# Routed experts: the gated hidden features are transposed by VectorE in 32x32 blocks, two tiles an iteration, and y is weighed by ScalarE

## The chip, the cores and the metric

The kernel runs on one core of a Trainium2 chip. The metric is the time of one execution on the device, in microseconds (us). Five engines run their own instruction streams and meet at semaphores: TensorE (PE in the rows; its weight loads are PEld), VectorE (DVE), ScalarE (ACT), GpSimd (POOL), which here also issues the indirect DMAs, and SyncE (SP), which issues plain DMAs.

## The reference, cut to what matters

A small language-model block over 4096 tokens of 256 features: embeddings, one attention layer, and a mixture-of-experts layer. Only the last concerns the change. Each token chooses 4 of 8 experts; a shared expert is added too.

```python
gate = jnp.einsum('bsd,ed->bse', x, Wg) + routing_bias
_, top_idx = jax.lax.top_k(gate, K)                      # K = 4 of E = 8
...
out = _swiglu(x, Ws1, Ws2, Ws3)                          # the shared expert
h1 = jnp.einsum('bsd,ehd->ebsh', x, W1)                  # D = 256, H = 682
h2 = jnp.einsum('bsd,ehd->ebsh', x, W2)
eo = jnp.einsum('ebsh,edh->ebsd', jax.nn.sigmoid(h1) * h1 * h2, W3)
out = out + jnp.einsum('ebsd,bse->bsd', eo, weights)
```

Everything is float32.

## The kernel before, in words

`build` runs four stages one after the other: `embed_and_project`, `attend`, `route_and_share` (router, shared expert, and the lists of which token goes to which expert), and `experts`, the routed experts. The change is in `experts` alone; the stages ahead of it are untouched.

`experts` works through a list of NTILES = 135 tiles. A tile n is 128 token slots of one expert. Its expert number and its place in the slot table are read from small lists at run time (`expert_of`, `tile_of`: a value is loaded from SBUF into a register of the engine's sequencer). For one tile:

- **gather** (POOL, L1964 and L1965): the 128 token rows are gathered from `xn_scratch` into `xs`, by the indices in `gidx`. `xs` and `gidx` have one buffer each.
- **tokens_in** (DVE, L2058): writes `gidx` for a later tile from the table `slots`.
- **rows_T** (PE, L1998, two transposes into `pX`; then ACT, L2104, which copies `pX` to `xT`).
- **up** (PE, L2004): four matmuls into `pH` (first factor) and four into `pV` (second factor). Each float32 matmul leaves two MATMUL records, so x8 in the trace.
- **silu_of** (ACT, L2109): `sl` = Silu(`pH`). **hidden_of** (DVE, L2072): `g` = `sl` * `pV`, 128 tokens by 682 features.
- **hidden_T** (PE, L2013): six transposes of `g`, 114 features each, into `pT`. **features** copies `pT` to `hT`: four of the six by ACT (L2114), two by DVE (L2077).
- **down_of** (PE, L2021): six matmuls of `hT` with W3 into `pD` (x12 in the trace).
- **tokens_out** (DVE, L2064 and L2066): the scatter indices `sidx` and the routing weights `wcol`. **weighed** (DVE, L2083): `y` = `pD` * `wcol`.
- **add** (POOL, L1972 and L1973): an indirect DMA adds `y` into `sum_scratch`; POOL waits until it has landed before it goes on.

The order on each engine is written by hand. With `it` the loop's counter:

- PE, `step(it+1, it)`: up to `pH` of tile it+1, hidden_T of it, rows_T of it+2, up to `pV` of it+1, down_of it.
- DVE: features(it), tokens_in(it+3), hidden_of(it+1), tokens_out(it), weighed(it).
- ACT: silu_of(it+1), features(it), rows_T(it+2).
- POOL: gather(it+3), add(it).

So rows_T(it+3), in the next step of PE, needs gather(it+3) landed, which needs tokens_in(it+3) of DVE, and may start only after rows_T(it+2) has read `xs`.

`wait(engine, n, signal, k)` waits until the signal has been raised k times for tile n; with k = 0 it waits for the signal of tile n-1.

Of the kernel before, what the change touches and what calls it, by code (L numbers as in the profile page):

```python
# [5 lines left out]
P = 128  # L6
# [3 lines left out]
ALU = mybir.AluOpType  # L10
ACT = mybir.ActivationFunctionType
X = mybir.AxisListType.X
DS = bass.ds

B, T, D = 16, 256, 256
# [16 lines left out]
E1, HF, HT, NHT = 9, 682, 114, 6  # L32
NE, TOPK = 8, 4
NTE = NT
NTILES = TOPK * NT + NE - 1
# [30 lines left out]
def wait(eng, it, signal, k):  # L66

    eng.wait_ge(signal.sem, signal.at(it, k))  # L68
# [634 lines left out]
def attend(nc, sems, loaded, consts, F_d, tm_d, n_d, x_d, h_d, wo, h2_d):  # L703
# [14 lines left out]
    SL = NP2 * NCH  # L718
    HH = 2
    with ExitStack() as ctx:  # L720
# [8 lines left out]
        Fs = sb("Fs", [P, NP2, NG, NA, 2, P])  # L729
        Qb = sb("Qb", [P, NP2, NG, NA, HH, P])  # L730
        Wb = sb("Wb", [P, NP2, NG, NA, 4, HH, CH])
        Fw = sb("Fw", [P, NG, NA, P])
        Fwb = sb("Fwb", [P, NG, NA, 4, HH, CH])
        NPs = sb("NPs", [P, 4, NG, NA, CH])
# [12 lines left out]
        lpA, lpB = sb("lane_prod_A", [P, 2048]), sb("lane_prod_B", [P, 1024])  # L747
        Xb = sb("Xb", [P, NP2, 4, NG, NA, HH, CH])

# [1144 lines left out]
def experts(nc, sems, loaded, consts, before, empty, W12, W3, w_in, tile, expert, xn_d, acc_d, slot_d, out):  # L1894
# [3 lines left out]

    HH = HF // 2
    with ExitStack() as ctx:
        sb, ps = sbufs(nc, ctx), psums(nc, ctx)

# [2 lines left out]
        def sig(name, per=1):  # L1907
            signals.append(Signal(nc, sems, "p5_" + name, per))
            return signals[-1]

        slots = sb("slots", [P, NE * NTE + 1, 2])
        ident5 = sb("ident5", [P, P])
        gidx = sb("gidx", [P, 1], I32)
        sidx = sb("sidx", [P, 1], I32)
        wcol = sb("wcol", [P, 1])
# [1 line left out]
        xs = sb("xs", [P, D])  # L1917
        xT = sb("xT5", [P, KC, P])
        sl = sb("sl5", [P, 2, HH])
        g = sb("g5", [P, NHT * HT])  # L1920
        hT = sb("hT5", [HT, NHT, P])
        y = sb("y5", [P, D])

        pH = ps("pH5", [P, 2, 512])
        pV = ps("pV5", [P, 2, 512])
        pT = ps("pT5", [P, 2, 512])
        pX = ps("pX5", [P, 512])
        pD = ps("pD5", [P, 512])

        g_in, s_in, w_col = sig("g_in"), sig("s_in"), sig("w_col")  # L1930
        gathered = Signal(nc, sems, "p5_gathered", 16, first=0)
        adding = Signal(nc, sems, "p5_adding", 16, first=0)
        added = sig("added")
        moved, carried, xt_p, xt, silu, hidden, up_h, down = [signal.onward(rises) for signal, rises in before]
        up_v, ht_p, ht_a, ht_v, scaled = sig("up_v"), sig("ht_p"), sig("ht_a"), sig("ht_v"), sig("scaled")
        done = sig("done")
        block = ctx.enter_context(nc.Block())

# [49 lines left out]
        @block.tensor  # L1988
        def _(pe):
            mm = nc.tensor.matmul  # L1990
            pe.wait_ge(consts.sem, consts.count(4))
            pe.wait_ge(w_in.sem, w_in.count(16 * 2 * B))

            def rows_T(n):
                pe.wait_ge(gathered.sem, n * 16 + 16)
                wait(pe, n, xt, 0)
                for c in range(KC):
                    last = pe.transpose(pX[:, c * P:(c + 1) * P], xs[:, c * P:(c + 1) * P], ident5[:])  # L1998
                last.then_inc(xt_p.sem, 1)

            def up(n, e, m, bank, signal):
                for i in range(2):
                    for c in range(KC):
                        last = mm(bank[:, i, 0:HH], xT[:, c, :], W12[:, DS(e, 1), c, m, i * HH:(i + 1) * HH].rearrange("p o n -> p (o n)"),  # L2004
                                  start=(c == 0), stop=(c == KC - 1))
                last.then_inc(signal.sem, 1)

            def hidden_T(n):
                wait(pe, n, hidden, 1)
                wait(pe, n, ht_a, 0)  # L2010
                wait(pe, n, ht_v, 0)
                for t in range(NHT):
                    last = pe.transpose(pT[0:HT, t // 4, t % 4 * P:(t % 4 + 1) * P], g[:, t * HT:(t + 1) * HT], ident5[:])  # L2013
                last.then_inc(ht_p.sem, 1)

            def down_of(n, e):
                wait(pe, n, ht_a, 1)
                wait(pe, n, ht_v, 1)
                wait(pe, n, scaled, 0)
                for t in range(NHT):  # L2020
                    last = mm(pD[:, 0:D], hT[:, t, :], W3[:, DS(e, 1), t, :].rearrange("p o n -> p (o n)"), start=(t == 0), stop=(t == NHT - 1))  # L2021
                last.then_inc(down.sem, 1)

            def expert_of(n):
                return pe.value_load(expert[0:1, DS(n, 1)], min_val=0, max_val=NE - 1)

            def step(n, last):
                e = expert_of(n)
                wait(pe, n, xt, 1)
                wait(pe, n, silu, 0)  # L2030
                up(n, e, 0, pH, up_h)
                if last is not None:
                    e_last = expert_of(last)
                    hidden_T(last)
                rows_T(n + 1)
                up(n, e, 1, pV, up_v)
                if last is not None:
                    down_of(last, e_last)

            rows_T(0)  # L2040
            step(0, None)
            with pe.Fori(0, NTILES - 1) as it:
                step(it + 1, it)
            hidden_T(NTILES - 1)
            down_of(NTILES - 1, expert_of(NTILES - 1))

        @block.vector
        def _(dve):
            dve.wait_ge(loaded.sem, loaded.count(16 * 2))
            dve.wait_ge(consts.sem, consts.count(4))  # L2050
            def tile_of(n):
                return dve.value_load(tile[0:1, DS(n, 1)], min_val=0, max_val=NE * NTE)  # L2052

            def tokens_in(n):

                if not isinstance(n, int) or n > 0:
                    dve.wait_ge(gathered.sem, n * 16)
                dve.tensor_copy(gidx[:], slots[:, DS(tile_of(n), 1), 0]).then_inc(g_in.sem, 1)  # L2058

            def tokens_out(n):  # L2060

                wait(dve, n, added, 0)
                t = tile_of(n)
                dve.tensor_copy(sidx[:], slots[:, DS(t, 1), 0]).then_inc(s_in.sem, 1)  # L2064
                wait(dve, n, scaled, 0)
                dve.tensor_copy(wcol[:], slots[:, DS(t, 1), 1]).then_inc(w_col.sem, 1)  # L2066

            def hidden_of(n):
                wait(dve, n, up_v, 1)
                wait(dve, n, silu, 1)  # L2070
                wait(dve, n, ht_p, 0)
                dve.tensor_tensor(g[:, 0:HF].rearrange("p (i n) -> p i n", i=2), sl[:], pV[:, :, 0:HH], ALU.mult).then_inc(hidden.sem, 1)  # L2072

            def features(n):
                wait(dve, n, ht_p, 1)
                wait(dve, n, down, 0)
                dve.tensor_copy(hT[:, 4:NHT, :], pT[0:HT, 1, 0:(NHT - 4) * P].rearrange("p (t n) -> p t n", n=P)).then_inc(ht_v.sem, 1)  # L2077

            def weighed(n):
                wait(dve, n, down, 1)  # L2080
                wait(dve, n, w_col, 1)
                wait(dve, n, added, 0)
                dve.tensor_scalar(y[:], pD[:, 0:D], wcol[:, 0:1], None, ALU.mult).then_inc(scaled.sem, 1)  # L2083

            tokens_in(0)
            tokens_in(1)
            tokens_in(2)
            hidden_of(0)
            with dve.Fori(0, NTILES - 1) as it:
                features(it)  # L2090
                tokens_in(it + 3)
                hidden_of(it + 1)
                tokens_out(it)
                weighed(it)
            tokens_out(NTILES - 1)
            features(NTILES - 1)
            weighed(NTILES - 1)

        @block.scalar
        def _(act):  # L2100
            def rows_T(n):
                wait(act, n, xt_p, 1)
                wait(act, n, up_v, 0)
                act.activation(xT[:].rearrange("p c n -> p (c n)"), pX[:, 0:D], ACT.Copy).then_inc(xt.sem, 1)  # L2104

            def silu_of(n):
                wait(act, n, up_h, 1)
                wait(act, n, hidden, 0)
                act.activation(sl[:], pH[:, :, 0:HH], ACT.Silu).then_inc(silu.sem, 1)  # L2109

            def features(n):
                wait(act, n, ht_p, 1)
                wait(act, n, down, 0)
                act.activation(hT[:, 0:4, :].rearrange("p t n -> p (t n)"), pT[0:HT, 0, :], ACT.Copy).then_inc(ht_a.sem, 1)  # L2114

            load_table(act, True)
            rows_T(0)
            silu_of(0)
            rows_T(1)
            with act.Fori(0, NTILES - 1) as it:  # L2120
                silu_of(it + 1)
                features(it)
                rows_T(it + 2)
            features(NTILES - 1)

# [79 lines left out]
```

## Time and profile before

| | |
|---|---|
| median of 3 runs | 2894.53 us (2890.65 to 2911.34) |
| the profiled execution, its own time | 2911.45 us |
| its span in the trace | 2909.7 us |
| stage `experts` in that span | from about 1781 us to the end |
| PE busy over the span | 88% |
| DVE, ACT, POOL busy over the span | 47%, 31%, 41% |

The span is cut by the page into 40 slices of 72.7 us. The last 15 slices are the routed experts. A row of a timeline gives the start in the span, the duration, the engine, the line, the operation, what is written and read, and in square brackets how long the engine was idle before it and what it waited for. "issue" means that the engine waited for nothing that the profile shows, its own sequencer for example. The ends of matmuls are modelled, and pipelined matmuls overlap, so durations of PE rows add up to a little more than the time they take.

### The profile page before, as it was taken

Reading aid. Unit: us, or ns where it says so; the run is one execution under the profiler, and the core shown is the slowest. Engines: PE = TensorE matmul, PEld = TensorE weight load, DVE = VectorE, ACT = ScalarE, POOL = GpSimd, SP = SyncE. Lnnn points to the kernel's source line nnn. Section 1 sums busy time; section 2 is a strip of 40 time slices with the busy share of each in tenths; the row PEclk is TensorE's granted clock in tenths of the full one; section 3 lists DMA queues with packets and bytes.
Section 4 is the critical chain, followed back from the end, with each engine's and each line's share of the span. In section 5 each row is a group of like instructions: output and inputs, shape, how many; then the busy total and the mean of one; then the engine's idle time right before and its main releaser. Section 6 shows DMA issues by size and latency. Waiting matters only on the chain. (4 is left out here: it accounts for less than half of the span.)

```text
span 2909.7 us, 83473 instructions
## 1 busy us (share of the span) xinstructions
PE 2549.0 (88%) x28894; PEld 2016.6 (69%) x28895; DVE 1372.2 (47%) x3807; ACT 887.7 (31%) x2092; POOL 1181.2 (41%) x1210
## 2 busy tenths in 40 slices
PE   5887764988888888889699997999999999999996
PEld 3555544777767777767578885777777777777774
DVE  3676566766666657665445553222222222222221
ACT  2555431434334334443322331222222222222221
POOL 4455442534444445344234443333333333333332
PEclk8999875988888889897799998999999999999998
DMA  2334337545354545454533331122111111111113
GB/s 49 115 120 130 90 95 136 108 97 117 83 107 101 109 94 113 93 122 83 125 110 96 111 116 53 33 32 32 32 32 32 32 32 32 32 32 32 32 32 81
DMA packets 435403, 225.95 MB, mean 78 GB/s; under 512 B 284955, under 2 KB 417520, under 8 KB 433090
## 3 DMA queue, kind: packets, MB, share of 16 engines
q1 hardware_dynamic: 399618, 180.35, 24.9%
q0 software_dynamic: 35584, 42.43, 9.4%
q8 instruction: 186, 3.05, 0.4%
q14 instruction: 15, 0.12, 0.0%
HBM read 138.94 MB, written 87.95 MB: 78 GB/s over the span
## 5 line engine op out<-in xcount | busy, mean ns | idle before, releaser
L2021 PE MATMUL pD<-W,hT 114*128 x1620 | 374.3, 381 | 6.4 <-DVE hT L2077 6.4
L2021 PEld LDWEIGHTS pD<-W,hT 114*128 114x128 f32 x1620 | 309.5, 191 | 68.1 <-issue 6.7
L2004 PE MATMUL pH<-W,xT 128*128 x1080 | 333.6, 451 | 1.3 <-ACT xT L2104 1.3
L2004 PE MATMUL pV<-W,xT 128*128 x1080 | 332.1, 450 | 0.0
L1446 ACT ACTIVATE Ps<-pS,nm 128x224 f32<-128x224 f32 (+7 forms) x512 | 166.6, 377 | 411.6 <-DVE nm L1291 411.6
L2109 ACT ACTIVATE sl<-pH 128x682 f32<-128x682 f32 x135 | 99.8, 739 | 616.5 <-PE pH L2004 616.5
L2004 PEld LDWEIGHTS pH<-W,xT 128*128 128x128 f32 x1080 | 205.5, 190 | 88.5 <-issue 3.3
L1169 PE MATMUL pS<-KS,Qh 64*64 64x32 f32 (+7 forms) x2048 | 216.7, 322 | 42.4 <-issue 42.0
L2004 PEld LDWEIGHTS pV<-W,xT 128*128 128x128 f32 x1080 | 194.7, 190 | 78.3
L1973 POOL DMA_INDIRECT sum_scratch<-y,sidx x135 | 214.9, 1592 | 70.7 <-issue 70.7
L2077 DVE COPY hT<-pT 114x256 f32<-114x256 f32 x135 | 57.3, 425 | 342.6 <-PE pT L2013 342.6
L2072 DVE TENSOR_TENSOR g<-sl,pV 128x682 f32<-128x682 f32 x135 | 116.9, 866 | 201.6 <-PE pV L2004 201.6
L1169 PEld LDWEIGHTS pS<-KS,Qh 64*64 64x64 f32 x2048 | 135.6, 149 | 79.6 <-issue 75.7
L1964 POOL TENSOR_TENSOR step<-zero 128x1 f32<-128x1 f32 x137 | 26.4, 193 | 389.3 <-DMA sum_scratch<-y,sidx 375.3
L1291 DVE TENSOR_REDUCE nm<-pS 128x2 f32<-128x64 f32 (+7 forms) x256 | 115.7, 452 | 127.3 <-PE pS L1180 125.7
L1686 PE MATMUL pU<-xT,W12s 128*114 128x256 f32 x768 | 171.8, 384 | 0.0
L245 POOL DMA_INDIRECT E<-in_emb,idx x152 | 145.9, 960 | 53.7 <-issue 53.5
L1965 POOL DMA_INDIRECT xs<-xn_scratch,gidx x137 | 136.1, 993 | 69.9 <-issue 68.9
L1171 PE MATMUL pK<-KS,Hb 64*64 64x128 f32 (+6 forms) x1792 | 162.2, 301 | 0.2 <-issue 0.2
L1195 PE MATMUL pT<-ident,Ps 128*128 128x128 f32 (+3 forms) x776 | 145.4, 318 | 14.4 <-issue 12.6
L1686 PEld LDWEIGHTS pU<-xT,W12s 128*114 128x114 f32 x768 | 137.4, 181 | 28.2
L1108 PE MATMUL pA<-Fs,Wb 64*64 64x64 f32 x2080 | 123.1, 246 | 32.0 <-DVE RW L1271 19.8
(274 smaller groups left out, 5217.5 us busy)
## 6 DMA issues: line engine op xcount, KB each, us to landing
heads_scratch<-FT SPq DMA_DIRECT2D x16, 1536.0 KB, 5.1
Fs<-heads_scratch SPq DMA_DIRECT2D x36, 512.0 KB, 5.4
W<-in_w SPq DMA_DIRECT2D x16, 684.0 KB
Fw<-heads_scratch SPq DMA_DIRECT2D x19, 512.0 KB
xt_scratch<-NPs SPq DMA_DIRECT2D x72, 128.0 KB
lane_M<-xt_scratch SPq DMA_DIRECT2D x18, 512.0 KB, 5.4
Qb<-heads_scratch SPq DMA_DIRECT2D x72, 128.0 KB, 4.9
Wb<-heads_scratch SPq DMA_DIRECT2D x72, 128.0 KB, 4.5
```

Source lines behind the costliest of these rows:

```text
L245: pool.indirect_dma_start(out=E[:, a, EO[i]:EO[i] + EW[i]], out_offset=None, in_=emb[i], in_offset=bass.IndirectOffsetOnAxis(ap=idx[:, a, ...
L1108: last = mm(gkq[pair(i), g, :].rearrange("p (b m t) -> p b m t", b=2, m=2), Wb[pair(i), n % 2, g, a, q, :, :], Fs[pair(i), n % 2, g, a, :, ...
L1169: mm(pS[pair(1 - i), b, g % 2, 0:w], Qh[pair(i), e % 2, g, :, :], KS[pair(i), e % 2, g, 0:w], start=(g % 2 == 0), stop=False)
L1171: mm(pK[pair(i), b, g % 2, 0:w], Hb[pair(i), e % 2, g, :, :], KS[pair(i), e % 2, g, 0:w], start=(g % 2 == 0), stop=False)
L1195: last = pe.transpose(pT[0:w, g, :], Ps[:, e % 2, g, P * second:P * second + w], ident3[:])
L1446: last = act.activation(Ps[:, e % 2, g, 0:CH * (c + 1)], pS[:, b, g % 2, 0:CH * (c + 1)], ACT.Exp, bias=nm[:, e % 2, g:g + 1])
L1686: last = mm(pU[0:HT, t % 4, m, :], W12s[:, c, m, t * HT:(t + 1) * HT], xT[:, c, :], start=(c == 0), stop=(c == KC - 1))
L1965: pool.indirect_dma_start(out=xs[:], out_offset=None, in_=xn_d, in_offset=bass.IndirectOffsetOnAxis(ap=gidx[:], axis=0)).then_inc(gathered ...
L1973: pool.indirect_dma_start(out=acc_d, out_offset=bass.IndirectOffsetOnAxis(ap=sidx[:], axis=0), in_=y[:], in_offset=None, compute_op=ALU.ad ...
L2004: last = mm(bank[:, i, 0:HH], xT[:, c, :], W12[:, DS(e, 1), c, m, i * HH:(i + 1) * HH].rearrange("p o n -> p (o n)"), start=(c == 0), stop ...
L2021: last = mm(pD[:, 0:D], hT[:, t, :], W3[:, DS(e, 1), t, :].rearrange("p o n -> p (o n)"), start=(t == 0), stop=(t == NHT - 1))
L2072: dve.tensor_tensor(g[:, 0:HF].rearrange("p (i n) -> p i n", i=2), sl[:], pV[:, :, 0:HH], ALU.mult).then_inc(hidden.sem, 1)
```

## The change

In `experts` and nowhere else:

- `hidden_T` of PE is gone, and with it `pT` and both `features`. DVE transposes `g` itself, in blocks of 32x32: `g` is now laid out in six pieces of 128 columns (114 used), and `turn` issues 16 transposes a tile, one for each pair of a row of blocks q (32 tokens) and a column of blocks j (32 features), each over the six pieces, 32 partitions by 6x32 elements. `hT` has two buffers.
- `turn` is split: the blocks of q = 0, 1 (8 instructions) come behind `hidden_of(n + 1)`, those of q = 2, 3 behind `tokens_out(n)`.
- DVE's order in an iteration is now hidden_of(n+1), half of turn(n+1), tokens_in(n+3), tokens_out(n), the other half of turn(n+1).
- `weighed` moves from DVE to ACT, behind rows_T(n+2).
- Each half of `pH` and `pV` has 342 columns instead of 341; the loops do two tiles an iteration on PE, DVE and ACT, so that the number of `hT`'s buffer is a constant. POOL's loop is unchanged.

```diff
-            def hidden_T(n):
-                wait(pe, n, hidden, 1)
-                wait(pe, n, ht_a, 0)
-                wait(pe, n, ht_v, 0)
-                for t in range(NHT):
-                    last = pe.transpose(pT[0:HT, t // 4, t % 4 * P:(t % 4 + 1) * P], g[:, t * HT:(t + 1) * HT], ident5[:])
-                last.then_inc(ht_p.sem, 1)
-
-            def down_of(n, e):
-                wait(pe, n, ht_a, 1)
-                wait(pe, n, ht_v, 1)
+            def down_of(n, e, b):
+                wait(pe, n, turned, 1)
                 wait(pe, n, scaled, 0)
...
                 up(n, e, 0, pH, up_h)
-                if last is not None:
-                    e_last = expert_of(last)
-                    hidden_T(last)
                 rows_T(n + 1)
+                wait(pe, n, hidden, 0)
                 up(n, e, 1, pV, up_v)
                 if last is not None:
-                    down_of(last, e_last)
+                    down_of(last, expert_of(last), b)
...
+            def turn(n, b, quarters, free):
+
+                wait(dve, n, hidden, 1)
+                if free:
+                    wait(dve, n - 1, down, 0)
+                for q in quarters:
+                    for j in range(QR):
+                        last = dve.transpose(hT[32 * j:32 * (j + 1), b, :, 32 * q:32 * (q + 1)], g[32 * q:32 * (q + 1), :, 32 * j:32 * (j + 1)])
+                if quarters[-1] == QR - 1:
+                    last.then_inc(turned.sem, 1)
...
-            with dve.Fori(0, NTILES - 1) as it:
-                features(it)
-                tokens_in(it + 3)
-                hidden_of(it + 1)
-                tokens_out(it)
-                weighed(it)
+            turn(0, 0, range(QR), False)
+            with dve.Fori(0, (NTILES - 1) // 2) as it:
+                for b in range(2):
+                    n = it * 2 + b
+                    hidden_of(n + 1)
+                    turn(n + 1, 1 - b, range(2), True)
+                    tokens_in(n + 3)
+                    tokens_out(n)
+                    turn(n + 1, 1 - b, range(2, QR), True)
...
+            def weighed(n):
+                wait(act, n, down, 1)
+                wait(act, n, w_col, 1)
+                wait(act, n, added, 0)
+                act.activation(y[:], pD[:, 0:D], ACT.Copy, scale=wcol[:, 0:1]).then_inc(scaled.sem, 1)
...
+                    silu_of(n + 1)
+                    rows_T(n + 2)
+                    weighed(n)
```

**DVE, from the head of the loop to `g` and `gidx`.** Before, in program order (ISA and TENSOR_LOAD are instructions of the sequencer, here those that fetch the tile's number; L68 is a wait):

```order
L2077 COPY hT<-pT 114x256
L2057 ISA
L2052 ISA
L2052 TENSOR_LOAD tile
L2052 ISA x2
L2058 ISA
L2058 COPY gidx<-slots 128x1
L68 REGISTER_ALU
L2072 TENSOR_TENSOR g<-sl,pV 128x682
```

The same place in the changed kernel, whose line numbers differ:

```order
L2065 TENSOR_TENSOR g<-sl,pV 128x6x114
L68 REGISTER_ALU
L2075 STREAM_TRANSPOSE hT<-g 32x6x32 x8
L2050 REGISTER_ALU
L2045 ISA
L2045 TENSOR_LOAD tile
L2045 ISA x2
L2051 ISA
L2051 COPY gidx<-slots 128x1
```

The write of `gidx` stood ahead of `g`; it now stands behind `g` and eight transposes.

**PE, from the end of the first factor to the start of the second.** Before (the last of the four matmuls into `pH`, then hidden_T, rows_T, and the first into `pV`):

```order
L2004 MATMUL pH<-W,xT 128x341
L2025 ISA
L2025 TENSOR_LOAD expert
L2025 ISA x2
L2013 MATMUL pT<-ident,g 114x128 x6
L1995 ISA
L1998 MATMUL pX<-ident,xs 128x128 x2
L2004 ISA
L2004 MATMUL pV<-W,xT 128x341
```

And in the changed kernel:

```order
L2007 MATMUL pH<-W,xT 128x342
L1998 ISA
L2001 MATMUL pX<-ident,xs 128x128 x2
L2007 ISA
L2007 MATMUL pV<-W,xT 128x342
```

Six transposes are gone; the two of rows_T, which need the gather, now follow the first factor directly.

## Rows read from the trace of the kernel before

**Rows 1.** The page: span and busy time of each engine

```profile
span 2909.7 us, 83473 instructions
PE 2549.0 (88%) x28894; PEld 2016.6 (69%) x28895; DVE 1372.2 (47%) x3807; ACT 887.7 (31%) x2092; POOL 1181.2 (41%) x1210
```

**Rows 2.** Busy time by stretch, all engines: stretch, length, busy (instructions), granted clock, DMA, GB/s

```profile
1800.00:2870.00 1070.00, 1070.00 (x4784) 815.61 (x4783) 296.49 (x798) 217.46 (x399) 393.45 (x530) 1.00 0.20 32
```

**Rows 3.** The chain that ended last, one tile of it: start, us, what

```profile
2302.70 2.59 PE pD L2021 x12
2305.29 2.30 PE pH L2004 x8
2307.59 0.66 PE pT L2013 x6
2308.24 0.22 PE pX L1998 x2
2308.46 2.29 PE pV L2004 x8
```

**Rows 4.** Timeline of about one tile, all engines

```profile
2300.03 0.38 PE L1998 MATMUL pX<-ident,xs 128*128 128x128 f32 x2
...
2300.31 0.42 DVE L2077 COPY hT<-pT 114x256 f32<-114x256 f32 x1 [2.55 <-PE pT L2013]
2301.26 0.15 DVE L2058 CAST gidx<-slots 128x1 int32 x1 [0.52 <-issue]
...
2302.90 0.87 DVE L2072 TENSOR_TENSOR g<-sl,pV 128x682 f32<-128x682 f32 x1 [1.48 <-PE pV L2004]
2303.26 0.19 POOL L1964 TENSOR_TENSOR step<-zero 128x1 f32<-128x1 f32 x1 [2.91 <-DMA sum_scratch<-y,sidx]
2303.93 0.99 POOL L1965 DMA_INDIRECT xs<-xn_scratch,gidx  x1 [0.48 <-issue]
...
2306.12 0.19 POOL L1972 TENSOR_TENSOR step<-zero 128x1 f32<-128x1 f32 x1 [1.19 <-DVE y L2083]
...
2311.29 0.19 POOL L1964 TENSOR_TENSOR step<-zero 128x1 f32<-128x1 f32 x1 [2.88 <-DMA sum_scratch<-y,sidx]
```

**Rows 5.** Groups by shape, DVE: line, operation, names, shapes, count, busy us, mean ns

```profile
L1271 DVE STREAM_TRANSPOSE RW<-Wb 128x256 f32<-128x256 f32 x130 | 56.5, 434 | 0.0
```

**Rows 6.** Timeline of DVE in the attention stage: transposes back to back

```profile
1102.41 0.43 DVE L1271 STREAM_TRANSPOSE RW<-Wb 128x256 f32<-128x256 f32 x1
1102.77 0.40 DVE L1303 STREAM_TRANSPOSE OT<-T 128x256 f32<-128x256 f32 x1
1103.10 1.18 DVE L1346 TENSOR_REDUCE lane_A<-lane_prod_B 128x128 f32<-128x1024 f32 x1
```

**Rows 7.** Timeline of the stage's start: first index write to first use of the gathered rows

```profile
1785.02 0.15 DVE L2058 CAST gidx<-slots 128x1 int32 x1 [6.43 <-issue]
1785.32 0.19 POOL L1964 TENSOR_TENSOR step<-zero 128x1 f32<-128x1 f32 x1 [2.16 <-DVE gidx L2058]
1786.02 1.02 POOL L1965 DMA_INDIRECT xs<-xn_scratch,gidx  x1 [0.51 <-POOL step L1964]
...
1789.09 0.66 PE L1998 MATMUL pX<-ident,xs 128*128 128x128 f32 x2 [19.35 <-DMA xs<-xn_scratch,gidx]
```

**Rows 8.** Timeline of the last tile's end

```profile
2874.97 0.87 DVE L2072 TENSOR_TENSOR g<-sl,pV 128x682 f32<-128x682 f32 x1 [1.48 <-PE pV L2004]
...
2889.49 0.48 DVE L2083 TENSOR_SCALAR y<-pD,wcol 128x256 f32<-128x256 f32 x1 [5.26 <-PE pD L2021]
```

**Rows 9.** PE busy by stretch in the attention stage: stretch, length, busy (instructions), granted clock, DMA, GB/s

```profile
1018.00:1020.00 2.00, 0.85 (x26) 1.00 0.60 86
...
1022.00:1024.00 2.00, 2.00 (x55) 0.50 0.67 182
...
1044.00:1046.00 2.00, 0.79 (x21) 0.90 1.40 118
1046.00:1048.00 2.00, 2.00 (x45) 0.50 0.84 278
```

## What will it do to the time?

> **What bounds the kernel now.** I read the page first: PE is busy for 88% of the span, nobody else for half of it [rows 1]. Then the busy time by stretch: between 1800 and 2870 us, which is the routed experts, PE is busy for 1070.00 of 1070 us at a granted clock of 1.00, the upper level of 2.4 GHz, while DVE has 296 us of work, ACT 217 and POOL 393 [rows 2]. The chain of waits says the same with no other engine in it: one tile is 2.59 (pD) + 2.30 (pH) + 0.66 (pT) + 0.22 (pX) + 2.29 (pV) = 8.06 us of PE [rows 3]. So a tile costs what PE's instructions cost, and each other engine is judged by one thing: is it late for PE once PE is faster? The timeline of one tile answers that [rows 4], and shows what is nearly late: POOL. From its step at 2303.26 to the next at 2311.29 it idles by 1.19 us for y, so it needs 6.84 us a tile at least.
>
> **What the change removes.** Six transposes of PE, 0.66 us [rows 3]. If nothing else were late, a tile would take 8.06 - 0.66 = 7.40 us. Gone too are the copies hT<-pT of DVE (0.42 us [rows 4]) and ACT, and y from DVE.
>
> **What it adds on DVE.** Sixteen block transposes a tile of 6x32 = 192 elements a partition. The trace has block transposes of 256 elements, 128 partitions: 0.43 and 0.40 us alone [rows 5, 6], but back to back they start 0.36 and 0.33 us apart [rows 6]. 682 elements took 0.87 us [rows 4], and 256 took 0.43 [rows 5], so an element costs (0.87 - 0.43) / 426 = 1.03 ns, and 64 fewer save 0.07 us. That gives a pitch of 0.26 to 0.29 us; alone, 0.34 to 0.37. I take 0.28: the transposes depend on nothing but one wait at the head. A bound above is 0.37, no overlap at all. Half a turn is then 8 x 0.28 + 0.07 for the last one's tail = 2.3 us (2.1 to 3.0). The rest of DVE: g 0.87, three small copies at 0.15 [rows 4], some 0.3 us of gaps. In all 0.87 + 4.6 + 0.45 + 0.3 = 6.2 us a tile (up to 7.5). DVE as such would fit beside 7.40 us of PE.
>
> **What it moves, and why that decides.** The order listings show that the write of gidx for tile n+3 now stands behind g of n+1 and eight transposes. Before, it came 1.64 us ahead of g (2301.26 against 2302.90 [rows 4]), and the gather was issued at 2303.93, when POOL was free. POOL's gather(n+3) needs gidx; PE's rows_T(n+3), in the very next step, needs the gather; the second factor stands behind rows_T; and g of n+2 waits for that factor. xs has one buffer, and three gathers ahead of the loop don't help: gather(n+3) can't be had before DVE has come past g of n+1. This closes a ring around DVE, POOL, the DMA and PE, once a tile:
>
> - rows_T's first transpose to the start of g: 2300.03 to 2302.90 = 2.87 us [rows 4] (PE's own work in it: 0.22 + 2.29 = 2.51 [rows 3]; with PE starting from rest I take 2.80);
> - g 0.87, the wait for it 0.05 (estimate), half a turn 2.3;
> - a gap ahead of gidx: before it was 0.52 us, since the fetch of the tile's number had only one short copy in front [rows 4]; behind a longer instruction it should vanish. I take 0.05, bound 0.5;
> - gidx 0.15; to POOL's step 0.15, step and issue 0.70 (1785.17 to 1785.32 to 1786.02 [rows 7]; 2303.26 to 2303.93 = 0.67 in the loop [rows 4]): I take 0.97 for all three;
> - from the gather's issue to PE's first transpose on its rows: 1786.02 to 1789.09 = 3.07 us [rows 7].
>
> Sum: 2.80 + 0.87 + 0.05 + 2.3 + 0.05 + 0.97 + 3.07 = **10.1 us a tile**, bounds 9.8 and 11.3 (above, pitch 0.37 adds 0.7 and the gap 0.45). PE has 7.4 us to do in it, so it idles about 2.7 us, between the first factor and rows_T. POOL needs 6.84 and now waits for gidx; its add, 6.84 us behind gidx, lands about when the next tile's g begins, before tokens_out asks for it, so the scatter is no second ring. y on ACT is hidden (ACT has 1.6 us of work a tile left).
>
> The Trainium skill, TensorE: Matmul & The Clock Gate, section on the array's architectural detail, says that VectorE's queue holds eight instructions in strict order. By it the sequencer hands over the eight transposes early and fetches the tile's number while they run, so the gap would be 0 and the ring 10.0 us; by the row of 0.52 us it would be 10.6. The Trainium skill, VectorE: DVE Perf Modes, section on rules for kernel authors, speaks against this change: it sends a 128x128 transpose to TensorE where a result in PSUM will do, and keeps VectorE's for single 32x32 blocks. The rows agree: 0.66 us on PE against 16 x 0.28 = 4.5 us on DVE.
>
> **The clock.** PE now never pauses, and the clock is 1.00 throughout [rows 2]. In the attention stage it pauses: PE idled 1.15 of 2 us at 1018 and 1.21 of 2 us at 1044, and both times the clock stood at 0.50 (1.2 GHz) a little later, with PE busy again [rows 9]. The last pD group, after 6.4 us of idling, took 4.99 us, from 2884.46 to its y at 2889.49, against 2.59 [rows 3, 8]. A pause of 2.7 us in every tile is longer than both of those, so I expect a stretch at half clock behind most of them. What then lies behind the pause is rows_T and pV, which are in the ring: 2.51 us become 5.0, and the ring 12.6 us. If it reaches into pD and pH, these grow from 4.9 towards 9.8 us and may outlast the 7.5 us that the rest of the ring gives them. If it comes late or ends early, less is lost. I take four fifths of the 2.5 us: **12.1 us a tile**.
>
> **The sum.** Tiles whose rows_T waits for a gather of the loop: 133 (gathers 3 to 135). 133 x (12.1 - 8.06) = +537 us. At the end DVE no longer sits behind the last scatter: before, the last y came at 2889.49, 14.5 us after g at 2874.97 [rows 8]; now it is 0.87 + 4.5 + 0.6 for DVE, 5.0 for pD: about 11, so -3 us. Against the profiled execution's own 2911.45 us that is 3445; it lies 17 us above the median of 2894.53, so against the median 3429, and I say 3430 us.
>
> **The rivals.**
> 1. *The ring as above, but the clock holds*: 133 x (10.1 - 8.06) - 3 = +268, 3163 us (bounds 9.8 and 11.3: 3120 to 3323). For it: in this stage the matmuls are large and PE is busy for three quarters of the time. Against it: [rows 9]. 25%.
> 2. *The ring, with half clock nearly always*: PE's 7.4 us become 14.8 at most, and the ring with a slow pitch and half clock 11.3 + 2.5 = 13.8. From 13.2 us up, 3575 us and more, to 3790. 13%.
> 3. *Faster*: the gather isn't late, and PE bounds at 7.40 us: 134 x -0.66 - 3 = -91, 2803 us. For that gidx would have to be written 0.97 + 3.07 us before rows_T is due, and rows_T is due 2.59 + 2.30 = 4.9 us after pV's end [rows 3]: so 0.85 us after it, before g itself is done at 0.20 + 0.87. It decides at a half turn of about nothing; only if gathers ran further ahead than I read from the code could it hold. 4%.
> 4. *DVE is the bound*, at 7.5 to 8.1 us a tile, with the gather hidden for the reason of 3: 2815 to 2900 us. 2%.
>
> My forecast, 11.3 to 13.2 us a tile (3320 to 3575 us), has the remaining 56%. Range: from the clock that holds (3150) to a ring of 13.6 us (3630). A measurement of this kernel can tell about 1% from no change. Faster by over 1%: 0.05; within 1%: 0.01; slower: 0.94.
>
> **What the changed profile would show.** The ring: PE idle ahead of pX, waiting for the DMA xs<-xn_scratch, some 133 times and 2 to 3 us each, where before it never waited; POOL's step of the gather waiting for gidx rather than for the scatter; tiles 10 to 13 us apart. The pitch: sixteen STREAM_TRANSPOSE a tile about 0.28 us apart, 0.34 each. The clock: a granted clock of 0.75 to 0.85 in the stage, and pV groups of up to 5 us; if it reads 1.00, rival 1 holds. I am wrong altogether if PE isn't idle ahead of pX, or if DVE is busy nearly all the time.

## The result, and the profile after

| | before | after |
|---|---|---|
| median | 2899.06 us (4 runs, 2890.65 to 2911.34) | 3417.09 us (4 runs, 3397.64 to 3424.39) |
| ratio of the times | | 1.175, 95% interval 1.169 to 1.181 |
| profiled execution, own time; span | 2911.45 us; 2909.7 us | 3418.92 us; 3417.2 us |
| first to last gather of the routed experts | 1089.8 us | 1614.4 us |
| PE busy in the stage's middle; granted clock | 100%; 1.00 | 74%; 0.89 |

The change costs 518 us. The stretch from the first to the last of the 137 gathers, which leaves the stages ahead out, grew by 525 us; over 133 tiles that is 3.94 us each, 8.06 before and 12.0 now. The page's head, which answers to [rows 1]:

```profile
span 3417.2 us, 83001 instructions
PE 2635.2 (77%) x28084; PEld 1990.5 (58%) x28085; DVE 2023.9 (59%) x5697; ACT 873.0 (26%) x2092; POOL 1184.2 (35%) x1210
```

No engine is near its full load. Busy time by stretch, which answers to [rows 2] (PE, PEld, DVE, ACT, POOL, granted clock):

```profile
1800.00:3370.00 1570.00, 1155.26 (x3930) 794.15 (x3930) 925.68 (x2624) 200.72 (x394) 393.19 (x527) 0.89 0.13 22
```

PE idles for a quarter of the time, DVE for 41%. Work that is spread over engines which are all partly idle means that they wait for each other in turn, and the waits of the same stretch name the turn:

```profile
POOL step L1967 <- DVE gidx L2051: 1085.5, 131, 9.8
DVE g L2065 <- PE pV L2007: 597.4, 131, 7.3
ACT y L2110 <- DVE wcol L2059: 551.0, 131, 4.2
PE pX L2001 <- DMA xs<-xn_scratch,gidx: 412.4, 131, 4.2
```

Read as a ring: POOL waits for DVE's gidx, PE for POOL's gather, DVE for PE's pV, 131 times each in 1570 us, that is once every 11.98 us. PE's wait for the gather, 3.1 us a tile, is new. The page's chain that ended last, which was all PE in this stage before, now goes through PE, the gather's DMA, DVE and POOL:

```profile
PE 15%; DMA 11%; DVE 11%; issue 5%; DVEq 4%; POOL 1%; POOLq 1%; ACT 0%; ACTq 0%
```

One tile of the timeline, at full clock, answers to [rows 4]:

```profile
3378.21 0.99 POOL L1968 DMA_INDIRECT xs<-xn_scratch,gidx  x1 [0.48 <-ACT y L2110]
...
3381.00 0.44 PE L2001 MATMUL pX<-ident,xs 128*128 128x128 f32 x2 [3.22 <-DMA xs<-xn_scratch,gidx]
3381.27 2.47 PE L2007 MATMUL pV<-W,xT 128*128 x8
3383.57 2.75 PE L2015 MATMUL pD<-W,hT 114*128 x12
3383.93 0.87 DVE L2065 TENSOR_TENSOR g<-sl,pV 128x684 f32<-128x684 f32 x1 [3.43 <-PE pV L2007]
3384.92 3.04 DVE L2075 STREAM_TRANSPOSE hT<-g 32x192 f32<-32x192 f32 x8
3387.98 0.15 DVE L2051 CAST gidx<-slots 128x1 int32 x1
3389.05 0.99 POOL L1968 DMA_INDIRECT xs<-xn_scratch,gidx  x1 [0.49 <-ACT y L2110]
```

From gather to gather: 2.79 (to pX) + 2.93 (to g) + 4.05 (to gidx) + 1.07 (to the next gather's issue) = 10.84 us. (The row puts the 0.49 us ahead of the gather down to y, but before the change it was as long, 0.48, with nothing named [rows 4], so y isn't what holds it.) Most tiles are slower than this one. From pX to g, 46 of the 135 tiles take 2.9 to 3.0 us, the other 89 take 3.4 to 5.5, and the mean of all is 4.01. Here is one of the slowest:

```profile
2311.95 0.99 POOL L1968 DMA_INDIRECT xs<-xn_scratch,gidx  x1 [0.49 <-ACT y L2110]
...
2314.87 0.69 PE L2001 MATMUL pX<-ident,xs 128*128 128x128 f32 x2 [2.96 <-DMA xs<-xn_scratch,gidx]
2315.35 4.77 PE L2007 MATMUL pV<-W,xT 128*128 x8
2320.33 0.87 DVE L2065 TENSOR_TENSOR g<-sl,pV 128x684 f32<-128x684 f32 x1 [6.09 <-PE pV L2007]
```

The pV group takes 4.77 us instead of 2.47, and pX to g 5.46 us instead of 2.93. In this group the granted clock is 0.50, the lower level of 1.2 GHz:

```profile
2315.40:2320.00 4.60, 4.60 (x10) 2.74 (x10) 0.00 (x0) 0.00 (x0) 0.00 (x0) 0.50 0.25 29
```

In most slow tiles only a part of the group ran at that level. Over the whole stage, the group of pV's records by the page (count, busy us, mean ns), and their shortest, median and longest in ns by the view of the line:

```profile
L2007 PE MATMUL pV<-W,xT 128*128 x1080 | 468.4, 594 | 0.0
```

```profile
L2007 PE MATMUL pV<-W,xT x1080: 448/453/781, 1784.0 to 3383.3; 128*128 x180
```

The longest and the mean show how much of pV's work ran at the lower level, which is used below.

### The profile page after: what moved, and what is told of

Its sections match the earlier page's. It is cut to its first block and busy times, and to the rows that moved or that the text cites. A ratio compares the mean times of both kernels' runs of the same rounds, so it can differ in the third digit from the quotient of the medians.

```text
span 3417.2 us, 83001 instructions
## 1 busy us (share of the span) xinstructions
PE 2635.2 (77%) x28084; PEld 1990.5 (58%) x28085; DVE 2023.9 (59%) x5697; ACT 873.0 (26%) x2092; POOL 1184.2 (35%) x1210
## 3 DMA queue, kind: packets, MB, share of 16 engines
q8 instruction: 186, 3.05, 0.4%
## 5 line engine op out<-in xcount | busy, mean ns | idle before, releaser
L2075 DVE STREAM_TRANSPOSE hT<-g 32x192 f32<-32x192 f32 x2160 | 798.1, 369 | 46.1 <-issue 0.2
L2065 DVE TENSOR_TENSOR g<-sl,pV 128x684 f32<-128x684 f32 x135 | 117.2, 868 | 608.5 <-PE pV L2007 608.4
L2007 PE MATMUL pV<-W,xT 128*128 x1080 | 468.4, 594 | 0.0
L2001 PE MATMUL pX<-ident,xs 128*128 128x128 f32 x272 | 68.3, 338 | 437.9 <-DMA xs<-xn_scratch,gidx 437.9
L2015 PE MATMUL pD<-W,hT 114*128 x1620 | 389.7, 392 | 6.5 <-DVE hT L2075 6.5
L2015 PEld LDWEIGHTS pD<-W,hT 114*128 114x128 f32 x1620 | 330.1, 204 | 90.4 <-issue 37.2
L2007 PEld LDWEIGHTS pV<-W,xT 128*128 128x128 f32 x1080 | 257.0, 249 | 127.1 <-issue 82.4
L2001 PEld LDWEIGHTS pX<-ident,xs 128*128 128x128 f32 x272 | 30.7, 157 | 511.5 <-DMA xs<-xn_scratch,gidx 491.2
L2099 ACT ACTIVATE xT<-pX 128x256 f32<-128x256 f32 x136 | 52.1, 383 | 828.6 <-PE pV L2007 821.4
L2110 ACT ACTIVATE y<-pD,wcol 128x256 f32<-128x256 f32 x135 | 63.9, 473 | 572.6 <-DVE wcol L2059 564.7
```

Source lines behind the costliest of these rows:

```text
L2015: last = mm(pD[:, 0:D], hT[0:HT, b, t, :], W3[:, DS(e, 1), t, :].rearrange("p o n -> p (o n)"), start=(t == 0), stop=(t == NHT - 1))
L2065: dve.tensor_tensor(g[:, :, 0:HT].rearrange("p (i t) n -> p i t n", i=2), sl[:].rearrange("p i (t n) -> p i t n", n=HT), pV[:, :, 0:HH].re ...
L2075: last = dve.transpose(hT[32 * j:32 * (j + 1), b, :, 32 * q:32 * (q + 1)], g[32 * q:32 * (q + 1), :, 32 * j:32 * (j + 1)])
```

## The experiments

A tile's time is given below as 8.06 us plus the growth of the stretch from first to last gather, over 133.

### Where gidx is written

**e1: ahead of g.** DVE's loop of the changed kernel, with tokens_in back at its head:

```diff
+                    tokens_in(n + 3)
                     hidden_of(n + 1)
                     turn(n + 1, 1 - b, range(2), True)
-                    tokens_in(n + 3)
                     tokens_out(n)
```

> Against the changed kernel, DVE writes gidx (tokens_in of n+3) ahead of g again; nothing else differs. The ring theory: the late index is what costs. With it early the gather is hidden, PE doesn't idle ahead of pX, the clock is 1.00, and a tile costs the larger of PE's 7.40 us and DVE's work, 0.87 + 16 x 0.38 + 0.45 + 0.2 of gaps = 7.6 us. 3417 - 133 x (12.0 - 7.6) = 2830 us, 2800 to 2870, faster than the kernel before. The rival, that the sixteen transposes themselves are what slows the tile: gidx's place changes nothing, 3400 us or so.

Measured: 2952.97 us, ratio to before 1.016 (1.010 to 1.022). The stretch is 1137.9 us, 8.4 us a tile. So the place of gidx alone is worth 3.6 of the 3.94 us, with the transposes all still on DVE; but the tile isn't at 7.6 us, and the number missed. Its waits from 1900 to 2800 us:

```profile
ACT y L2110 <- DVE wcol L2059: 444.3, 107, 4.2
POOL step L1967 <- DMA sum_scratch<-y,sidx: 302.2, 107, 2.9
POOL step L1975 <- ACT y L2110: 169.7, 104, 4.9
PE pX L2001 <- DMA xs<-xn_scratch,gidx: 64.3, 59, 2.5
```

POOL no longer waits for gidx; it waits for its own scatter and for y, and y on ACT waits for wcol, some 4.2 us every time. wcol stands behind the eight transposes too. That makes a second ring: wcol, y, the scatter, POOL, the gather, PE and g, behind which the next wcol comes; e5 below tests it. I had expected PE not to wait for the gather at all; it still did, 59 times and 64.3 us in all.

**e2: directly behind g.**

```diff
                     hidden_of(n + 1)
+                    tokens_in(n + 3)
                     turn(n + 1, 1 - b, range(2), True)
-                    tokens_in(n + 3)
                     tokens_out(n)
```

> gidx directly behind g, ahead of all transposes. The ring theory: the half turn of 8 x 0.38 = 3.06 us leaves the ring, a gap of about 0.5 us for the tile's number comes in: 10.9 - 3.06 + 0.5 = 8.3 us at full clock, PE idles about 0.9 us a tile, and the clock costs up to 0.5 us more. 8.3 to 8.8 us a tile, 2930 to 3000 us. The rival (transposes as such): 3400 us or so.

Measured: 2931.28 us, ratio 1.012 (1.006 to 1.018); the stretch is 1145.4 us, 8.5 us a tile. It is 8 us longer than e1's although the profiled execution is 30 us shorter (2932.98 against 2963.22): e1's first gather came at 1793.0 us and e2's at 1756.1, behind stages that the two kernels share. Differences of that size between runs are not the stage's, and for them the stretch is the better measure. Both numbers lie in the expected range, but not for the reason that I gave. Its waits, 1900 to 2800 us:

```profile
POOL step L1967 <- DMA sum_scratch<-y,sidx: 189.1, 67, 3.0
POOL step L1967 <- DVE gidx L2051: 116.5, 39, 5.5
DVE gidx L2051 <- issue: 6.2, 25, 0.4
```

The gap of 0.5 us ahead of gidx, which I had added to the ring, was hardly there (6.2 us over 107 tiles). Without it the ring alone would have given 10.84 - 3.06 = 7.8 us. POOL waited for its scatter more often than for gidx, and wcol is as late as in e1: by these waits it is mainly the second ring that brought the tile to 8.5 us. No run took that ring away from e2.

**e3: behind all sixteen transposes.**

```diff
                     turn(n + 1, 1 - b, range(2), True)
-                    tokens_in(n + 3)
                     tokens_out(n)
                     turn(n + 1, 1 - b, range(2, QR), True)
+                    tokens_in(n + 3)
```

> gidx behind all sixteen transposes and the two other copies. The ring theory: 8 x 0.38 + 0.2 = 3.2 us more in the ring, 14.1 us at full clock, with the clock's share some 15.3 us a tile: 3417 + 133 x 3.3 = 3860 us, 3750 to 3950. The rival that DVE's load sets the time: the same work in another order, 3417 us.

Measured: 4015.44 us, 16.5 us a tile. The same work on every engine, in another order, costs 600 us more: DVE's load isn't what counts. It is more than I expected (3750 to 3950 us). The eight transposes and two copies bring 3.3 us of the 4.5. The rest is the clock, whose mean between 1900 and 2800 us fell to 0.79: pX to g takes 5.15 us on average, 1.1 us more than in the changed kernel. PE idles for some 6.5 us ahead of pX in every tile (355.7 us in 55 times).

### The clock

**e4: PE is kept busy in its pause**, by 28 transposes of the identity into a bank that nobody reads:

```diff
+        pF = ps("pF5", [P, 512])
...
                 up(n, e, 0, pH, up_h)
+                if last is not None:
+                    for t in range(28):
+                        pe.transpose(pF[:, t % 4 * P:(t % 4 + 1) * P], ident5[:], ident5[:])
                 rows_T(n + 1)
```

> The changed kernel with 28 transposes of the identity more on PE a tile, between the first factor and rows_T, into a bank that nobody reads: 28 x 0.11 = 3.1 us of work in the pause. If the clock's fall behind the pause costs time, it now holds at 1.00 and a tile takes the ring at full clock, 10.9 us instead of 12.0: 3417 - 133 x 1.1 = 3270 us, 3240 to 3310. If the half clock is only a companion and costs nothing, or the clock doesn't hold, 3417 us or more.

Measured: 3277.64 us, ratio 1.129 (1.124 to 1.135). More work on PE makes the kernel 139 us faster. Between 1900 and 2800 us (the same columns as above) and in a tile:

```profile
1900.00:2800.00 900.00, 883.65 (x4794) 704.25 (x4793) 584.53 (x1657) 125.22 (x249) 246.31 (x331) 1.00 0.14 24
```

```profile
2300.45 0.44 PE L2002 MATMUL pX<-ident,xs 128*128 128x128 f32 x2
...
2303.38 0.87 DVE L2069 TENSOR_TENSOR g<-sl,pV 128x684 f32<-128x684 f32 x1 [3.40 <-PE pV L2008]
...
2311.27 0.44 PE L2002 MATMUL pX<-ident,xs 128*128 128x128 f32 x2
```

The clock holds at 1.00, and from pX to pX are 10.82 us: the ring at full clock, the sum of 10.84 read above. Over the whole stage a tile takes 10.95 us (the stretch is 1473.7 us), so the clock costs the changed kernel 12.0 - 10.95 = 1.05 us a tile. Read directly it is the same: pX to g takes 4.01 us on average there and 2.94 here. The half clock is a cause, not a companion.

### The second ring, and a kernel that is faster than both

**e5: gidx ahead of g, and tokens_out behind four transposes.**

```diff
+                    tokens_in(n + 3)
                     hidden_of(n + 1)
-                    turn(n + 1, 1 - b, range(2), True)
-                    tokens_in(n + 3)
+                    turn(n + 1, 1 - b, range(1), True)
                     tokens_out(n)
-                    turn(n + 1, 1 - b, range(2, QR), True)
+                    turn(n + 1, 1 - b, range(1, QR), True)
```

> Like e1 (gidx ahead of g), and tokens_out of n behind four transposes instead of eight. The theory for e1's miss: a second ring, around POOL, over two tiles. POOL issues the gather only once the scatter before has landed; the scatter waits for y; y on ACT waits for wcol, which DVE writes behind eight transposes. By e1's timeline: landing to the gather's issue 0.7, to rows_T 2.8, to g 2.9, g and eight transposes to y's start 5.1, y and POOL's step 1.5, scatter to its landing 4.4: 17.4 us for two tiles, 8.7, against 8.4 seen. Four transposes fewer take 1.5 us off it: 7.7 to 7.9 us, then next to DVE's own 7.6. Total 2896 - 133 x 0.3 = 2856 us, 2830 to 2880. If instead DVE's work is what holds e1 at 8.4 us, the same work in another order gives e1's 2950 again.

Measured: 2855.76 us, ratio 0.985 (0.981 to 0.989): 7.7 us a tile, as expected. That is faster than the kernel before by 1.5%, with the same instructions as the changed kernel. Its waits, 1900 to 2800 us:

```profile
POOL step L1967 <- DMA sum_scratch<-y,sidx: 330.4, 117, 3.1
ACT y L2110 <- DVE wcol L2059: 165.7, 63, 2.7
ACT y L2110 <- PE pD L2015: 147.6, 54, 2.9
DVE g L2065 <- PE pV L2007: 25.2, 60, 1.6
```

y waits for wcol only half the time and 2.6 us instead of 4.2, and DVE waits for PE by 0.2 us a tile on average. DVE is now nearly full: 829.6 of 900 us busy.

**e6: tokens_out directly behind g**, all sixteen transposes behind it.

```diff
+                    tokens_in(n + 3)
                     hidden_of(n + 1)
-                    turn(n + 1, 1 - b, range(2), True)
-                    tokens_in(n + 3)
                     tokens_out(n)
-                    turn(n + 1, 1 - b, range(2, QR), True)
+                    turn(n + 1, 1 - b, range(QR), True)
```

> Like e5, with tokens_out directly behind g, ahead of all transposes. The POOL ring loses 1.5 us more, y now waits for pD as it did before, and the ring falls under 7.4 us a tile. What is left is DVE's own 0.87 + 16 x 0.38 + 0.45 + 0.2 = 7.6 us and a wait of up to 0.4 us for the scatter before, which now lands about when g ends: 7.6 to 8.0 us a tile, 2830 to 2890 us. If DVE's work holds e1 at 8.4 us: 2950 again.

Measured: 2873.53 us, ratio 0.990 (0.987 to 0.994), 7.9 us a tile, in the expected range. y waits for pD all but once, but DVE now stands still behind g where the sequencer fetches the tile's number, with no transpose to cover it:

```profile
DVE sidx L2057 <- issue: 26.6, 61, 0.6
PE pD L2015 <- DVE hT L2075: 29.5, 56, 0.6
```

**e8: the kernel before, with gidx behind g**, and the transposes still on PE.

```diff
                 features(it)
-                tokens_in(it + 3)
                 hidden_of(it + 1)
+                tokens_in(it + 3)
                 tokens_out(it)
```

> The kernel before, with gidx of it+3 written behind g of it+1 instead of ahead of it; transposes stay on PE. The ring without any block transpose: 2.87 + 0.87 + 0.5 for the tile's number + 0.97 + 3.0 = 8.2 us against 8.06 of PE. The ring theory: 8.1 to 8.3 us a tile, PE waits for the gather by 0.1 to 0.3 us nearly every time, 2905 to 2935 us. The rival (only the work on DVE matters): PE never waits, 2896 us.

Measured: 2900.51 us, ratio 1.001 (0.998 to 1.005). The run says no change, where I expected 9 to 39 us more; between 1900 and 2800 us PE waited for the gather 3 times. The gap of 0.5 us ahead of gidx isn't there: behind g the tile's number is fetched while g is computed.

```profile
2301.88 0.86 DVE L2072 TENSOR_TENSOR g<-sl,pV 128x682 f32<-128x682 f32 x1 [2.16 <-PE pV L2004]
2302.82 0.15 DVE L2058 CAST gidx<-slots 128x1 int32 x1
```

The ring without a block transpose, 2.87 (pX to g) + 0.94 (to gidx) + 1.06 (to the gather) + 2.79 (to pX) = about 7.7 us, is under PE's 8.06 and doesn't show. The move of gidx past g alone would have cost nothing here; past g and eight transposes it costs 3.6 of the 3.94 us (e1).

### Why the transposes start 0.38 us apart

**e7 and e9** are the kernel before with rows of independent DVE operations added behind its last y. e7:

```diff
             weighed(NTILES - 1)
...
+            for i in range(8):
+                dve.transpose(cut32[0:32, i], src[0:32, :, 0:32])
+            for i in range(8):
+                j = i % 4
+                dve.transpose(quad32[32 * j:32 * (j + 1), i], src[0:32, :, 32 * j:32 * (j + 1)])
```

(and the same with 128x256, 128x192, 32x192 and copies)

> The kernel before, with rows of independent operations of DVE added behind its last y: 4 block transposes of 128x256, then 8 each of 128x192, 32x192 in one run, 32x6x32 cut out of six pieces, the same cut with the output in another quadrant each time, and 8 copies of 32x6x32. In the trace of before, two transposes of 128x256 that followed each other started 0.36 us apart and took 0.43; in the changed kernel the 32x6x32 start 0.38 us apart and take 0.37. If the cut or the quadrant costs the overlap, 128x192 and 32x192 start 0.28 us apart and the cut ones 0.38. If transposes one behind the other never overlap, all start as far apart as they last, 0.34 to 0.43 us, and the copies, which are no transposes, closer.

Its timeline of DVE, eight operations a row, four in the first:

```profile
2875.78 1.42 DVE L2106 STREAM_TRANSPOSE wide<-src 128x256 f32<-128x256 f32 x4
2877.12 2.15 DVE L2108 STREAM_TRANSPOSE flatA<-src 128x192 f32<-128x192 f32 x8
2879.20 2.14 DVE L2110 STREAM_TRANSPOSE flatB<-src 32x192 f32<-32x192 f32 x8
2881.28 2.14 DVE L2112 STREAM_TRANSPOSE cut<-src 32x192 f32<-32x192 f32 x8
2883.36 3.00 DVE L2115 STREAM_TRANSPOSE quad<-src 32x192 f32<-32x192 f32 x8
2886.38 1.43 DVE L2117 COPY copied<-src 32x192 f32<-32x192 f32 x8
```

Row starts over eight: 0.26 us apart for 128x192, 32x192 and the cut ones alike, (2886.38 - 2883.36) / 8 = 0.38 for those whose output goes to another quadrant each time. Neither the shape nor the stride costs the overlap; the quadrant does. e9 asks which property of it:

```diff
+            def quads(out, n, a, b, copy=False):
+                op = dve.tensor_copy if copy else dve.transpose
+                op(out[32 * b:32 * (b + 1), n], src[32 * a:32 * (a + 1), :, 32 * (n % 4):32 * (n % 4 + 1)])
...
+            for i in range(8):
+                quads(cross, i, 0, 1)
+            for i in range(8):
+                quads(outs, i, 0, i % 4)
...
```

(and five more pairs a, b)

> Behind the last y of the kernel before, eight block transposes of 32x6x32 each, with nothing to wait for, over groups of 32 partitions (quadrants) 0 to 3: in and out both in 1 (stay); 0 to 1 (cross); 0 to 0, 1, 2, 3 in turn (outmove); 0, 1, 2, 3 in turn to 0 (inmove); both in turn (both); four 0 to 0, then four 0 to 1 (pairs); and copies from 0 to 0, 1, 2, 3 in turn (copymove). e7 showed 0.26 us apart within a quadrant and 0.38 with the output in turn. If a change of quadrant from one instruction to the next is what holds an instruction back: stay, cross and pairs 0.26, outmove, inmove and both 0.38, copymove 0.24 instead of 0.17. If it is that output and input lie in different quadrants: cross, outmove, inmove and half of pairs 0.38, both 0.26. If only the output's change counts: inmove 0.26.

```profile
2883.47 2.18 DVE L2106 STREAM_TRANSPOSE stay<-src 32x192 f32<-32x192 f32 x8
2885.67 2.18 DVE L2106 STREAM_TRANSPOSE cross<-src 32x192 f32<-32x192 f32 x8
2887.86 3.04 DVE L2106 STREAM_TRANSPOSE outmove<-src 32x192 f32<-32x192 f32 x8
2890.92 3.03 DVE L2106 STREAM_TRANSPOSE inmove<-src 32x192 f32<-32x192 f32 x8
2893.97 3.05 DVE L2106 STREAM_TRANSPOSE both<-src 32x192 f32<-32x192 f32 x8
2897.03 2.30 DVE L2106 STREAM_TRANSPOSE pairs<-src 32x192 f32<-32x192 f32 x8
2899.34 2.10 DVE L2106 COPY copymove<-src 32x192 f32<-32x192 f32 x8
```

A transpose from quadrant 0 to 1 is no slower than one within 1, as long as its neighbours do the same (2.18 us for eight). Where the input, the output or both change quadrant from one instruction to the next, eight take 3.03 to 3.05 us: each starts only when the one before has ended. The Trainium skill, VectorE: DVE Perf Modes, section on two Vector instructions with no wait between them, states this rule: an instruction whose input or output starts in another quadrant than the last one's is held until all earlier ones have finished. The trace agrees, for transposes and for copies.

**e10: e5 with the transposes ordered by the output's quadrant.**

```diff
-                for q in quarters:
-                    for j in range(QR):
+                for j in range(QR):
+                    for q in quarters:
```

> e5 with the transposes of a turn ordered so that the output's quadrant stays for three instructions and the input's changes each time (before, the output's changed each time and the input's stayed for four); same work, four of them ahead of tokens_out as before. If any change of quadrant holds an instruction back, nothing changes: 0.38 us apart, 7.7 us a tile, e5's time within 0.5%. If only the output's change does, eight of the sixteen come 0.12 us earlier, DVE's work falls to 6.7 us, and a tile to about 7.5: 25 us less than e5.

Measured: 2868.65 us, ratio 0.989 (0.982 to 0.997), which overlaps e5's interval; the stretch is 1048.4 us against e5's 1047.4. Each transpose still starts behind a change of one quadrant, so nothing was gained.

## Why the prediction came out near, point by point

The time was forecast at 3430 us and measured at 3417. Two of its terms were wrong, in opposite directions, and most of the closeness is luck: the ring at full clock was 0.7 us a tile too short, the clock's share 0.9 us too large.

- **The bound before**, PE alone at 8.06 us a tile: right. **The sign and the mechanism**, a ring over DVE, POOL, the gather and PE closed by gidx behind eight transposes: shown by e1 and e3, which move nothing else; e2 agrees, but there the second ring is the longer one.
- **"Half a turn is 8 x 0.28 + 0.07 = 2.3 us"**: this step failed. I took the overlap from two neighbours of 128 partitions each, and the kernel's transposes change quadrant each time and don't overlap. The bound without overlap, 0.37, was the right end (0.38 measured); half a turn took 3.06 us. The estimate as such holds for transposes of one quadrant (0.26, e7).
- **"A gap ahead of gidx, I take 0.05"**: right; the rows show none, and e8 shows the fetch hidden behind g.
- **The other terms of the ring**: pX to g 2.93 (2.80 taken), the wait for g to end 0.12 (0.05), gidx to the gather's issue 1.07 (0.97), the gather to pX 2.79 (3.07, read from the stage's cold start). The ring at full clock is 10.84 us, not 10.1, inside the bounds of 9.8 and 11.3.
- **The clock, "I take four fifths of the 2.5 us"**: the mechanism is right (e4), and the lower level did follow most of the pauses (89 of 135 tiles), but the size is too large, since it mostly covered a part of what lies in the ring. The pV records have a mean of 594 ns, between 448 at the upper level and the longest, 781: (594 - 448) / (781 - 448) = 0.44. By this estimate somewhat under half of pV's work ran at the lower level, and e4 gives 1.05 us a tile where I took 2.0. The granted clock was 0.89, above the 0.75 to 0.85 forecast.
- **"y on ACT is hidden"**: true in the changed kernel, for a reason I didn't give. y waits for wcol by 4.2 us a tile, and only because the first ring is at 12 us does nobody miss it. With the first ring gone it is part of the next bound: e5, which only moves wcol and sidx ahead of four transposes, takes 0.7 us a tile off e1. So "the scatter is no second ring" holds only as long as the first ring is there.
- **The end**: last g to last y is 3383.93 to 3396.65, 12.7 us against 14.5, so -2 us instead of -3.
- **Rival 3**, which needed gidx early, is what e1 and e5 built. e1, by my own sum of DVE's work 7.6 us a tile, was at 8.4, since a second ring stood behind the first.

What stays open: e5's 7.7 us lies 0.3 us above PE's 7.4. By its busy time DVE is near its own limit and the POOL ring is near too; no run took one away alone. Nor was y left on DVE in the changed kernel.

## What to carry to other kernels

When work is moved onto an engine, price first what stands behind it in that engine's queue: a copy of 0.15 us that a gather waits for cost 3.6 us a tile here, while the 6 us of transposes themselves fitted. With single buffers draw the ring of waits, and add it up with every instruction in it; and look for the second ring before taking the first one's removal as the new bound. Small operations of VectorE that change quadrant from one to the next are to be priced at their full duration (0.37 us here), not at the distance of those that stay in one (0.26).

## What the runs showed of the hardware that I had not expected

- Block transposes of 32x192 start 0.26 us apart while input and output stay in their quadrants, also when these two differ, and 0.38 us apart when either changes. For copies of the same shape, with mean durations of 0.25 and 0.24 us, it is (2.10 - 0.25) / 7 = 0.26 us with the output moving, against (1.43 - 0.24) / 7 = 0.17 staying.
- Adding 3.2 us of useless PE work a tile made the kernel 139 us faster, since it kept the granted clock at 1.00.
- The clock's lower level didn't cover every pause's aftermath: with about 3 us of pause a tile some pV groups took 2.47 us, some 4.77 and most something between; in e3 with some 6.5 us of pause the mean clock was 0.79.
